# 23 sorted tiles a head in place of 24, gated tiles made ahead for the last head, and pair positions made by GpSimd

### What does this kernel compute?

```python
def _get_sel_gate(x, w, route_scale):
    logits = jnp.einsum('bsd,ed->bse', x, w).astype(jnp.float32)
    raw = logits.reshape(x.shape[0], x.shape[1], H, E)      # H = E = 8
    probs = jax.nn.sigmoid(raw)
    vals, idx = jax.lax.top_k(probs, K)                     # K = 2
    vals = vals / jnp.clip(vals.sum(-1, keepdims=True), 1e-09)
    vals = vals * route_scale
    return (jax.nn.one_hot(idx, E, dtype=vals.dtype) * vals[..., None]).sum(-2)
...
gate_v = _get_sel_gate(x, sel_v_w, rs)
gate_o = _get_sel_gate(x, sel_o_w, rs)
q = jnp.einsum('bsd,hpd->bhsp', x, q_w.reshape(H, P, D))
k = jnp.einsum('bsd,hpd->bhsp', x, k_w.reshape(H, P, D))
xv = jnp.einsum('bsd,hedp->bshep', x, v_w.reshape(H, E, D, P))
v = jnp.einsum('bshep,bshe->bhsp', xv, gate_v)
att = jax.nn.softmax(jnp.einsum('bhqp,bhkp->bhqk', q, k) * SCALE, axis=-1)
ctx = jnp.einsum('bhqk,bhkp->bqhp', att, v)
weighted = ctx[:, :, :, None, :] * gate_o[..., None]
out = jnp.einsum('bshep,hepd->bsd', weighted, o_w.reshape(H, E, P, D))
```

### What does the change do?

There are 23 sorted tiles a head (OT) in place of 24: turn, split, multiply, evict, put and load are cut to 23. In the front, VectorE keeps only the first comparison of the counts; ScalarE copies the ranks out of PSUM, GpSimd does the rest of the positions with adds by halves in place of reductions, and the first expert offsets and output gates are made by VectorE in step 1, at value tile 8. The gates of the last head are turned in step 7 in place of the front, loaded into another buffer before the puts, and the first four gated tiles are made while the sorted tiles of head 6 run. The adds of the rows of head 6 are spread over the last tiles.

```diff
+OT = ST - 1
...
-FREE_BODY = 4 + 2 * NT + ST // 4
+FREE_BODY = 4 + 2 * NT + OT // 4
...
-rt11 xv04 xv06 tv12 qk3 rt12 sl1 rk xv13 gt gz1 eqk3 nt tv04 bs rb wh0 tv06 xv07 tv13 gc wl0 xv05 tv07 xv11 wh1
-tv05 wl1 xv14 tv11 hs tv14 xv15 hm he hr hn xv16 tv15 ht te xv17 tv16 hc0 wh2 tv17 hc1 wl2
+rt11 xv04 xv06 tv12 qk3 rt12 sl1 rk cr pn xv13 gz1 eqk3 nt tv04 wh0 tv06 xv07 tv13 wl0 xv05 tv07 xv11 wh1 tv05
+wl1 xv14 tv11 hs tv14 xv15 hm he hr hn xv16 tv15 ht xv17 tv16 hc0 wh2 tv17 hc1 wl2
...
+def bank_user(j):
+
+    return j if j < OT else j - ACC
...
+LATE_ADDS = [(), (), (0, 1), (2,), (3, 4), (5,), (6, 7), ()]
+ADDED_BEFORE = [n for t, some in enumerate(LATE_ADDS) for n in some if n > t]
...
-        gate_b = [words(r_stage, 4 * KB * k, E * P).rearrange("p (e n) -> p e n", e=E) for k in range(4)]
+        gate_b = [words(r_v, 4 * KB * k, E * P).rearrange("p (e n) -> p e n", e=E) for k in range(4)]
...
-            sp.wait_ge(acc_free, ACC_FREE["gc",] + 1)
-            sp.dma_start(gate_dram, gates_turned).then_inc(gate_stored, 16)
-
             def load_gates(t):
 
+                if t == 0:
+                    sp.wait_ge(gates_in, 1)
+                    sp.dma_start(gate_dram, gates_turned).then_inc(gate_stored, 16)
                 if t < 4:
                     sp.wait_ge(gate_stored, 16)
-                    sp.wait_ge(ow_lo, 2 * FH)
+                    sp.wait_ge(score_ready, FH)
                 else:
                     sp.wait_ge(prod_ready, t - 3)
...
-                sp.dma_start(rows_sorted, rows_dram.rearrange("(j p) d -> p j d", p=P)).then_inc(rows_loaded, 16)
+                sp.dma_start(rows_sorted[:, 0:OT, :], rows_dram[0:OT * P, :].rearrange("(j p) d -> p j d", p=P))\
+                    .then_inc(rows_loaded, 16)
...
+                if last:
+                    for t in range(4):
+                        load_gates(t)
                 for n in range(ST // 2):
-                    if last and n == 8:
-                        for t in range(4):
-                            load_gates(t)
                     put_rows(h - 1, n)
...
+            def summed(values, out):
+
+                w = E // 2
+                tree = pair_tree.rearrange("p (a w) -> p a w", w=E)
+                link(pool.tensor_tensor(tree[:, :, 0:w], values[:, :, 0:w], values[:, :, w:2 * w], ALU.add))
+                w //= 2
+                link(pool.tensor_tensor(tree[:, :, 0:w], tree[:, :, 0:w], tree[:, :, w:2 * w], ALU.add))
+                return pool.tensor_tensor(out, tree[:, :, 0], tree[:, :, 1], ALU.add)
+
+            def place_pairs():
+
+                groups = FH * E
+                hits = [b.rearrange("p (g k) -> p g k", k=E) for b in pair_hits]
+                pool.wait_ge(acc_free, ACC_FREE["nt",] + 1)
+                link(summed(hits[0], tile_num))
+                full = [P, FH, E, E]
+                link(pool.tensor_tensor(pair_hits[0].rearrange("p (h e k) -> p h e k", h=FH, e=E),
+                                        tile_num.rearrange("p (h k) -> p h k", h=FH).unsqueeze(2).broadcast_to(full),
+                                        below[:, :, :].unsqueeze(1).broadcast_to(full), ALU.mult))
+                link(summed(hits[0], tile_base))
+                pool.tensor_tensor(tile_cum, tile_base, tile_num, ALU.add).then_inc(tiles_ready, 1)
+                link(pool.tensor_scalar(tile_base, tile_base, float(P), -1.0, ALU.mult, ALU.add))
+                pool.wait_ge(acc_taken, ACC_TAKEN["cr",] + 1)
+                ranks = pair_ranks.rearrange("p (t g) -> p t g", t=NT)
+                link(pool.tensor_tensor(ranks, ranks, tile_base.unsqueeze(1).broadcast_to([P, NT, groups]), ALU.add))
+                for s in range(2):
+                    link(pool.tensor_tensor(pair_hits[1].rearrange("p (t g) -> p t g", t=NT), ranks, sel_pick[:, s],
+                                            ALU.mult))
+                    link(summed(hits[1], pos_f[:, s].rearrange("p t h -> p (t h)")))
+                pool.tensor_copy(pos.rearrange("p h (t s) -> p s t h", s=2), pos_f).then_inc(pos_ready, 1)
+                pool.wait_ge(pos_ready, 1)
+                pool.tensor_copy(pos_now, pos[:, 0]).then_inc(pos_now_ready, 1)
...
+            def take_ranks():
+                act.wait_ge(acc_ready, ACC_AT["ra",] + 1)
+                act.wait_ge(sel_ready, 4)
+                act.copy(pair_ranks, accb(ACC_AT["ra",])[:, :]).then_inc(acc_taken, 1)
...
-                if not last:
+                if last:
+                    act.wait_ge(gates_out, 1)
+                    act.copy(gates_turned, sortedb(0)[0:NT * E, 0:P]).then_inc(gates_in, 1)
+                else:
                     next_weights(h, 0)
                 for g in range(SG):
                     sorted_high(h - 1, g)
                     if g == 2 and not last:
                         next_weights(h, 1)
+                    if g == 0 and last:
+                        act.wait_ge(acc_ready, acc_at("xv", h, NT - 1) + 1)
+                        out_weights_high(h, o_hl_last, 0)
                 take_context(h, 0)
-                for j in range(ST):
+                for j in range(OT):
                     if not by_vector(j):
                         take_out(h - 1, j)
                     if j == 2:
                         take_context(h, 1)
-                    if last and j in (2, 6):
-                        if j == 2:
-                            act.wait_ge(acc_ready, acc_at("xv", h, 2 * NT - 1) + 1)
-                        out_weights_high(h, o_hl_last, j // 4)
+                    if last and j == 2:
+                        act.wait_ge(acc_ready, acc_at("xv", h, 2 * NT - 1) + 1)
+                        out_weights_high(h, o_hl_last, 1)
+                    if last and j in (6, 12, 16, 20):
+                        gated_high((6, 12, 16, 20).index(j))
                     if j == 6 and not last:
                         next_weights(h, 2)
...
-                    link(dve.tensor_tensor(m1, m1, at, ALU.mult))
-                    link(dve.tensor_tensor(m2, m2, at, ALU.mult))
+                    link(dve.tensor_tensor(v1[:, :, 0:FH], m1[:, :, 0:FH], at[:, :, 0:FH], ALU.mult))
+                    link(dve.tensor_tensor(v2[:, :, 0:FH], m2[:, :, 0:FH], at[:, :, 0:FH], ALU.mult))
                     mine = slice(f * TH, (f + 1) * TH)
-                    for s, m in enumerate((m1, m2)):
-                        dve.tensor_scalar(out_gate[:, s, mine, :], m[:, :, FH:], 1.0 / (WSCALE * ASCALE), None, ALU.mult)
-
-                    def last_wide(s):
-                        return out_gate[:, s, mine, FH - 1:FH].broadcast_to([P, TH, E])
-
-                    link(dve.tensor_tensor(one[:, :, 0:FH], one[:, :, 0:FH], wide(m1)[:, :, 0:FH], ALU.mult))
-                    link(dve.tensor_tensor(two[:, :, 0:FH], two[:, :, 0:FH], wide(m2)[:, :, 0:FH], ALU.mult))
+                    link(dve.tensor_tensor(one[:, :, 0:FH], one[:, :, 0:FH], wide(v1)[:, :, 0:FH], ALU.mult))
+                    link(dve.tensor_tensor(two[:, :, 0:FH], two[:, :, 0:FH], wide(v2)[:, :, 0:FH], ALU.mult))
                     dve.tensor_tensor(gates[:, mine, :].rearrange("p t (h e) -> p t h e", e=E), one[:, :, 0:FH],
                                       two[:, :, 0:FH], ALU.add).then_inc(gates_ready, 1)
-                    link(dve.tensor_tensor(gate_last[:, mine, :], one[:, :, 2 * FH - 1, :], last_wide(0), ALU.mult))
-                    link(dve.tensor_tensor(gate_tmp, two[:, :, 2 * FH - 1, :], last_wide(1), ALU.mult))
-                    dve.tensor_tensor(gate_last[:, mine, :], gate_last[:, mine, :], gate_tmp, ALU.add).then_inc(last_gates, 1)
-                    dve.wait_ge(last_gates, f + 1)
-
-            scratch = [b[:, :] for b in route_buf]
-            nt, base, cum = (gsm[:, i] for i in range(3))
 
             def tile_counts():
 
                 dve.wait_ge(sel_ready, 4)
-                hits = scratch[0].rearrange("p (g k) -> p g k", k=E)
                 dve.wait_ge(acc_ready, ACC_AT["rn",] + 1)
                 totals = accb(ACC_AT["rn",])[:, 0:FH * E]
-                dve.tensor_tensor(hits, totals.unsqueeze(2).broadcast_to([P, FH * E, E]),
-                                  counts[:, :].unsqueeze(1).broadcast_to([P, FH * E, E]), ALU.is_gt)\
-                    .then_inc(acc_free, 1)
-                dve.wait_ge(acc_free, ACC_FREE["nt",] + 1)
-                link(dve.tensor_reduce(nt, hits, AX.X, ALU.add))
-
-            def bases():
-
-                full = [P, FH, E, E]
-                hits = scratch[1].rearrange("p (h e k) -> p h e k", h=FH, e=E)
-                link(dve.tensor_tensor(hits, nt.rearrange("p (h k) -> p h k", h=FH).unsqueeze(2).broadcast_to(full),
-                                       below[:, :, :].unsqueeze(1).broadcast_to(full), ALU.mult))
-                link(dve.tensor_reduce(base.rearrange("p (h e) -> p h e", h=FH), hits, AX.X, ALU.add))
-                link(dve.tensor_tensor(cum, base, nt, ALU.add))
```

(143 more changed lines are left out.)

21 lines of the change are left out of this document (7 added, 14 removed).

### What did one profiled run look like?

How to read it: one execution, slowest core, us unless ns; L and a number is a source line. 1 busy time by engine, 2 the same in 40 slices (tenths; PEclk the granted TensorE clock), 3 DMA queues, 4 the chain that set the end, 5 groups by cost and what they waited for, 6 DMA issues and landing times.

```text
span 877.9 us, 17199 instructions
## 1 busy us (share of the span) xinstructions
PE 811.9 (92%) x6577; PEld 403.4 (46%) x6578; DVE 618.4 (70%) x1215; ACT 299.3 (34%) x406; POOL 342.7 (39%) x347
## 2 busy tenths in 40 slices
PE   6899969878887899999999999999999999999778
PEld 2455544334433445544544544554454454454233
DVE  4533765687896757548887886886888688688575
ACT  5844644425401112431341351242134135114310
POOL 2533461340000160554265285347527528530070
PEclk9999979869997899999999999999999999999899
DMA  9330132000000134497198469639819847952971
GB/s 334 122 146 7 37 119 88 1 1 1 1 1 0 53 112 175 153 355 286 34 337 306 159 239 346 227 118 362 304 45 343 302 151 249 337 206 103 353 245 66
DMA packets 57337, 149.76 MB, mean 171 GB/s; under 512 B 7680, under 2 KB 10816, under 8 KB 55232
## 3 DMA queue, kind: packets, MB, share of 16 engines
q1 hardware_dynamic: 44160, 111.20, 35.5%
q0 software_dynamic: 12544, 36.71, 12.6%
q10 hardware_dynamic: 576, 1.05, 0.4%
HBM read 93.86 MB, written 55.08 MB: 170 GB/s over the span
## 4 chain that ended last, share of the span: by engine, by line
PE 81%; DVE 9%; DMA 5%; issue 3%; ACT 1%; POOL 0%; SPq 0%; DVEq 0%; ACTq 0%; POOLq 0%
PE bank L1522 56%; PE bank L1830 10%; PE bank L1844 4%; DMA outs_dram<-r_mid 2%; PE bank L1811 2%; PE bank L1797 2%; DVE r_w L1356 2%; PE bank L1564 2%; PE bank L1594 1%; DMA r_v<-qk_t 1%; PE bank L1610 1%; PE bank L1628 1%; PE bank L1782 1%; DMA r_stage<-gate_dram 1%; PE bank L1673 1%
## 5 line engine op out<-in xcount | busy, mean ns | idle before, releaser
L1522 PE MATMUL bank<-r_split,xt_split 128*128 128x512 f16 x1536 | 344.5, 380 | 5.5 <-DVE r_w L1356 5.5
L1522 PEld LDWEIGHTS bank<-r_split,xt_split 128*128 128x128 f16 x1536 | 150.0, 98 | 174.8 <-issue 8.3
L667 POOL DMA_INDIRECT rows_dram<-r_w,r_pt x112 | 140.3, 1252 | 143.6 <-ACT r_w L890 98.3
L1356 DVE SCALAR_TENSOR_TENSOR r_w<-bank,gate_h,r_w 128x128 f32<-128x128 f32 x448 | 156.8, 350 | 49.6 <-PE bank L1522 31.6
L680 POOL DMA_INDIRECT r_qk<-outs_dram,r_pt x112 | 117.8, 1052 | 102.6 <-DMA outs_dram<-r_mid 71.5
L1830 PE MATMUL bank<-r_w,r_mid 128*128 x504 | 112.0, 379 | 0.9 <-ACT r_w L903 0.4
L1522 PE MATMUL bank<-xt_split,r_v 128*128 128x512 f16 x384 | 87.7, 389 | 3.0 <-DVE r_w L1356 2.0
L1830 PEld LDWEIGHTS bank<-r_w,r_mid 128*128 128x128 f16 x504 | 49.1, 98 | 60.0 <-issue 6.8
L1522 PEld LDWEIGHTS bank<-xt_split,r_v 128*128 128x128 f16 x384 | 38.2, 100 | 50.1 <-issue 5.7
L1522 PE MATMUL bank<-r_w,xt_split 128*128 128x512 f16 (+1 forms) x288 | 54.4, 348 | 4.2 <-issue 3.1
L1844 PE MATMUL bank<-r_split,xt_split 128*128 128x512 f16 x192 | 45.1, 400 | 10.6 <-DVE xt_split L1470 10.6
(11 more groups left out here) (207 smaller groups left out, 973.7 us busy)
## 6 DMA issues: line engine op xcount, KB each, us to landing
outs_dram<-r_w SPq DMA_DIRECT2D x42, 512.0 KB
outs_dram<-r_mid SPq DMA_DIRECT2D x42, 512.0 KB, 4.6
r_stage<-v_w SPq DMA_DIRECT2D x8, 2048.0 KB, 7.6
r_stage<-o_w SPq DMA_DIRECT2D x8, 2048.0 KB, 11.7
r_v<-qk_t SPq DMA_DIRECT2D x8, 512.0 KB, 9.3
r_stage<-gate_dram SPq DMA_DIRECT2D x8, 512.0 KB, 7.8
xres<-x SPq DMA_DIRECT2D x2, 1024.0 KB, 12.4
out<-xres SPq DMA_DIRECT2D x8, 256.0 KB, 2.8
```

The costliest lines, as they stand in the source:

```text
L667: pool.indirect_dma_start(rows_dram, bass.IndirectOffsetOnAxis(ap=pos_now[:, n:n + 1], axis=0), ctx_rows[:, t, :], None).then_inc(rows_sca ...
L1356: ins = dve.scalar_tensor_tensor(out=v, in0=part, scalar=scale, in1=v, op0=ALU.mult, op1=ALU.add)
L1522: last = pe.matmul(bank[:, 0:width], stat(a, k), mov(b, k), start=(k == 0 and (a, b) == (0, 0)), stop=(k == KD - 1 and a == 1))
```

### How long did it take before?

| | |
|---|---|
| median of 3 runs | 881.67 us (881.38 to 882.47) |
| profiled execution | 879.76 us, span 877.9 us |
| mean granted TensorE clock | 0.961 |
| PE busy | 811.9 us (92%) |
| VectorE (DVE) busy | 618.4 us (70%) |
| ScalarE (ACT) busy | 299.3 us (34%) |
| GpSimd (POOL) busy | 342.7 us (39%) |
| PE busy in 250 to 300 us (routing and head 0) | 37.60 of 50 us, clock 0.89 |
| PE busy in 500 to 800 us | 300.00 of 300 us, clock 1.00 |
| PE busy in 800 to 830, 830 to 850, 850 to 878 us | 23.32, 15.33, 24.66 us, clock 0.89, 0.91, 1.00 |

### What was expected?

TensorE was taken to set the time nearly everywhere, with waits in the front and at the end. Savings of 8.5 + 5.4 + 10.6 + 1.5 = 26 us gave about 856 us, between 849 and 866.

### Did it help?

The edit saved 2.7% of the run time.

The changed kernel takes 858.16 us (median of four, 857.92 to 858.25) against 881.88 us: the ratio is 0.973, with a 95% interval of 0.9714 to 0.9747. That is 23.7 us faster; 856 was forecast. Its profiled execution has a span of 856.2 us, a mean granted clock of 0.972, and PE busy 800.5 us (93%). First, the groups of the page that answer to the earlier trace rows and to the first of the earlier trace rows.

The account below looks back on a forecast made before the run.

Parts of the forecast that it names:

- The front: In the front, work leaving VectorE's chain shortens TensorE's waits of 5.52 and 4.23 us (9.75 us), taken as 8.5 us.
- GpSimd hidden: In the front, GpSimd's replacement work takes 13 us, about 262 to 275 us, hidden before its next work at 291 us.
- the slowing that the prediction feared: GpSimd at half speed beside a busy VectorE, head 0 softmax and scatter waiting some 10 us; part of 885 us; slower: 0.03.
- The other fear: In step 7, new waits for gates stall TensorE by 20 us more; part of the 885 us case; slower: 0.03.
- The tile: In seven heads, three fewer matmuls each save 4.7 us and one transpose fewer some 0.7, together 5.4 us.
- The last head: At the end, four tiles ahead remove TensorE's 10.6 us wait on gated tiles; a steadier clock gives perhaps 1.5 us.
- The clock term: At the end, a steadier clock for the 192 matmuls, 45.1 us at 0.235 each against 0.222, gives back perhaps 1.5 us.
- VectorE keeps up: At the end, VectorE fits 9.8 us of paired operations beside evictions of 23 tiles, 15 us of TensorE, without falling behind.

### Why the prediction came out near the time, and where it was off

The main cause of the 23.7 us is that TensorE, which sets the time nearly everywhere, waits far less for VectorE in the two places where it did. In front, from the first router logits of the last half to the scores of step 1, its idle time fell from 15.2 to 4.7 us; at the gated tiles of the last head it fell from 10.6 us to nothing. Its matmuls in both places also ran at a higher clock. A smaller part is one sorted tile less in each of seven heads. With one part taken back at a time, the changed kernel lost 9.9 us (positions on VectorE again), 7.2 us (VectorE's and ScalarE's order of the last head as before, gates still loaded early) and 4.6 us (24 tiles). The three add up to 21.7 us. The expert offsets that left the front and the early loads of the gates were not taken back alone.

By stages of the two profiled executions, the change won 10.4 us up to the first context of step 1, 1.4 us from there to the first context of step 7, and 13.5 us behind it. The prediction's terms give 8.5, 4.6 and 12.9 us for the same stages. The mechanism was right in front and at the end, but that the total agreed is partly luck, since errors of several microseconds cancelled.

*The front, forecast at 8.5 us.* The prediction added two waits of TensorE, 5.52 and 4.23 us, and took off a little for other dependencies. Both waits nearly went: the first is 0, the second 0.81 us. With only the positions given back to VectorE the first returned, at 6.39 us, and the second stayed at 0.81, so the positions held the first and the expert offsets the second. But the term was wrong in two ways that partly cancelled.
- It was too small, since it priced two waits and neither the shorter ones nor the clock. From the first router logits to the scores of step 1 the changed kernel won 17.2 us, where the two waits are 9.75. Idle time gave 10.5 us of it. Nearly the same matmuls took 62.8 us in place of 69.5, at a mean clock of 1.00 in place of 0.88, which gave the other 6.7. Of this, 1.7 us are luck of the one execution that was profiled: five other kernels with the same TensorE work and the same waits there took 64.4 us. With the positions back on VectorE, the 60 matmuls behind the wait of 6.39 us took 15.56 us, where these five took 13.68 to 14.16.
- It left out where the work went. The expert offsets and output gates did not vanish: they became 6.3 us of VectorE's work in step 1 (327.44 to 333.7 us), and TensorE waited 5.42 us behind them at a group of transposes; with the slower work behind, 6.8 us of the lead were gone by the first context of step 1. The prediction had seen TensorE busy without a gap from 500 to 800 us and took from it that in all steps only TensorE's own work counts. In step 1, with the moved work in it, that was not so: VectorE's work was longer than TensorE could wait for it.

Moving those two pieces to other places of step 1, with the same work, cut the wait to 2.24 us, which now hung on a load of weights. The ratio fell from 0.973 only to 0.9707, with intervals that overlap. With that load also issued ahead of the larger one, the wait was gone and the ratio 0.966, which is 6.2 us less than the changed kernel. The swap of the loads alone brought nothing (ratio 0.9731), with the wait at 5.43 us. So VectorE's moved work ended last and the load lay under it.

*GpSimd hidden, forecast at 13 us of work until 275 us, with its next work at 291 us.* It stayed hidden. The work took 16.1 us, from 263.01 to 279.10, and 13.9 to 14.1 us in the five other executions with the same positions. The deadline was taken from the kernel before, and the change's own gain moved it: GpSimd's next work began at 283.43 us, and had waited for VectorE. So 4.3 us of slack were left in place of the 16 that were forecast, and 8.0 to 8.1 us in the other five. Two of GpSimd's operations overlapped with VectorE and took far longer: 1.63 us for one that elsewhere took 0.73, and 2.53 us for a cast that elsewhere took 0.41. So the slowing that the prediction feared is real, but it struck one or two operations and not all of them. The other fear, that the new waits for gates in step 7 cost TensorE 20 us, did not come true: its longest wait in step 7 is 1.73 us.

*The tile, forecast at 5.4 us.* Mis-sized a little. Putting the 24th tile back cost 4.6 us. The busy time is right: the sorted products fell from 112.0 to 107.2 us, and steps that wait for nothing shortened by 0.67 us each. But between the first contexts of steps 1 and 7 the changed kernel won only 1.4 us, where six times 0.67 are 4.0. With 24 tiles it took 441.3 us there and the kernel before 440.0, so other parts of the change cost some 1.3 us in these steps; which ones stays open.

*The last head, forecast at 10.6 us of waits and 1.5 us of clock.* Right in the waits: the 192 matmuls waited for nothing, after 10.6 us before. Half of the reason was missed. The prediction gave it all to tiles made ahead. With the old order and only the early loads, 5.1 us of waits came back, not 10.6; the traces point to the gates loaded ahead of the puts for the rest. The clock term was too small: the matmuls fell from 45.1 to 41.6 us, 3.5 in place of 1.5. And the tiles made ahead were not free, where the prediction had said that VectorE keeps up. TensorE waited 2.5 us in the sorted products of this step (1.73 and 0.72), where it had waited 0.8. Both times it waited for evictions by ScalarE, which had first made half of a gated tile and had waited for VectorE to do so.

### What carries over to other kernels?

Work that is moved off a critical stretch must be priced where it lands: take the moved duration, find how long whoever waits next for its new engine can wait, and look for the same slack in the DMA that feeds it. Take that deadline from where the change will put it, and not from the profile before. Price a wait of TensorE together with the matmuls behind it, by rows that follow such a wait, and read the clock column and not the busy share. Compare such rows over several executions, as the clock can differ between two with the same waits. Where a wait has two possible releasers, remove each alone and both together: one alone may show nothing.

### What did the runs show of the hardware?

At one and the same place of step 1, the work behind a long wait was slow and that behind a short one was not. After a wait of 5.42 us twelve matmuls took 3.81 us, after 5.43 us in another run 4.40, after 2.24 us 2.75, which is full speed. In the 6 us from the end of the long wait the granted clock was 0.72 in the first and, from 332 us, 0.61 in the second; it was 1.00 in the 6 us behind the short one. The levels between are means over stretches at 1.2 and at 2.4 GHz. In the routing a shorter wait sufficed. Behind a wait of 2.68 or 2.69 us, 14 matmuls took 2.34 to 2.82 us in six executions and 1.69 us in the seventh, that of the changed kernel; in one of the six the clock was 0.65 there, in the seventh 1.00. So the length of the last wait alone doesn't decide it, and the same instructions with the same waits can differ by 1.7 us from one execution to another.

VectorE held GpSimd up where one of its instructions that read two tensors in SBUF ran beside GpSimd's. In the changed kernel this happened twice:

```profile
266.02 0.73 POOL L676 TENSOR_TENSOR r_qk<-r_qk 128x256 f32<-128x256 f32 x1
...
270.86 1.63 POOL L676 TENSOR_TENSOR r_qk<-r_qk 128x256 f32<-128x256 f32 x1
...
276.31 2.53 POOL L701 CAST r_pt<-r_pt 128x128 int32<-128x128 f32 x1
```

```profile
270.69 1.22 DVE L1327 SCALAR_TENSOR_TENSOR r_v<-r_v 128x1024 f16<-128x1024 f32 x1
...
276.29 2.29 DVE L1332 SCALAR_TENSOR_TENSOR r_split<-r_stage,r_split 128x2048 f16<-128x2048 f32 x1 [0.36 <-ACT r_split L910]
```

The first GpSimd operation began 0.17 us after VectorE's and took 0.90 us longer than its twin; the cast began 0.02 us after one of 2.29 us and took 2.53. With the expert offsets moved inside step 1, the same code ran a little shifted, and the overlap fell on another pair:

```profile
269.24 1.25 DVE L1327 SCALAR_TENSOR_TENSOR r_v<-r_v 128x1024 f16<-128x1024 f32 x1
...
269.49 2.02 POOL L698 TENSOR_TENSOR r_qk<-r_qk,r_att 128x512 f32<-128x512 f32 x1
...
273.23 0.41 POOL L701 CAST r_pt<-r_pt 128x128 int32<-128x128 f32 x1
```

Here the cast, with no such instruction of VectorE beside it, takes 0.41 us, and the operation of L698 takes 2.02 us where it took 1.16 and 1.15 in the changed kernel. The Trainium skill, page "SBUF — State Buffer", section "Who interferes with whom", states that a VectorE instruction with two SBUF inputs contends with a GpSimd instruction that reads SBUF, that the port pair which the two share is an exclusive lock, and that the order of issue decides who is blocked. By that rule, the trace agrees: VectorE came first all three times and GpSimd was late. VectorE's products from PSUM (L1395), which have one SBUF tensor less, ran beside GpSimd's at 263.23 and 274.80 us with no such lengthening: 0.40 and 0.73 us, as their twins.
